# Output projection of an attention block: both column halves of Wo resident, the attention output read once in tiles of 128 tokens

**Profile.** How to read it: one execution, slowest core, us unless ns; L and a number is a source line. 1 busy time by engine, 2 the same in 40 slices (tenths; PEclk the granted TensorE clock), 3 DMA queues, 4 the chain that set the end, 5 groups by cost and what they waited for, 6 DMA issues and landing times.

```text
span 6912.4 us, 79636 instructions; the slowest of 8 cores (6883.5 to 6912.4 us)
## 1 busy us (share of the span) xinstructions
PE 5669.1 (82%) x30072; PEld 2853.4 (41%) x30072; DVE 1361.6 (20%) x2330; ACT 1687.6 (24%) x3084; POOL 55.2 (1%) x108
## 2 busy tenths in 40 slices
PE   1477887887887576999996899999999895989998
PEld 1223322322322235677664333333333234667765
DVE  3201211211211023111122321112221115111111
ACT  4132232232232111111112334333334301111111
POOL 0000000000000000000000000000000000000000
PEclk9988888888888788999998799999999997999999
DMA  6411111111111324666666200000000043666666
GB/s 199 118 27 28 27 26 31 26 23 32 25 23 23 72 81 101 161 153 154 149 161 154 63 14 7 16 14 14 14 14 7 7 115 69 153 157 156 154 151 144
DMA packets 1512815, 529.73 MB, mean 77 GB/s; under 512 B 1384182, under 2 KB 1474550, under 8 KB 1512444
## 3 DMA queue, kind: packets, MB, share of 16 engines
q1 hardware_dynamic: 1390332, 419.75, 26.1%
q10 hardware_dynamic: 107136, 69.22, 3.3%
q0 software_dynamic: 14976, 35.66, 2.9%
HBM read 474.19 MB, written 69.21 MB: 79 GB/s over the span
## 4 chain that ended last, share of the span: by engine, by line
PE 74%; DMA 13%; DVE 4%; ACT 4%; issue 3%; SPq 1%; ACTq 0%; DVEq 0%; POOLq 0%
PE pb L800 15%; PE pb L565 10%; PE pb L1063 10%; PE pb L1051 10%; PE pb L753 8%; DMA pool_b<-scr_wblk 5%; PE pb L1127 5%; PE pb L643 5%; PE pb L929 5%; PE pb L692 2%; DMA pool_f<-x 2%; DMA scr_wblk<-pool_b 1%; PE pb L762 1%; SPq L105 1%; ACT pool_f L828 1%
## 5 line engine op out<-in xcount | busy, mean ns | idle before, releaser
L800 PE MATMUL pb<-pool_f 128*65 128x512 f32 (+3 forms) x2560 | 1132.9, 572 | 0.0
L777 ACT ACTIVATE pool_f<-pb,tiny 128x512 f32<-128x512 f32 (+3 forms) x1280 | 755.5, 621 | 1356.9 <-PE pb L762 916.9
L1051 PE MATMUL pb<-arena_a,pool_b 128*128 128x256 bf16 x6144 | 737.7, 274 | 174.7 <-DMA pool_b<-scr_wblk 174.4
L565 PE MATMUL pb<-arena_a,pool_b 128*128 128x512 bf16 x3072 | 711.6, 391 | 157.3 <-DMA pool_b<-scr_whilo 157.3
L1127 PE MATMUL pb<-pool_b 128*128 128x512 bf16 x3072 | 689.8, 381 | 112.9 <-DMA pool_b<-scr_wblk 112.6
L1063 PE MATMUL pb<-arena_a,pool_b 128*128 128x256 bf16 x6144 | 735.0, 273 | 13.7 <-ACT pool_f L1140 13.3
L1051 PEld LDWEIGHTS pb<-arena_a,pool_b 128*128 128x128 bf16 x6144 | 601.3, 98 | 254.3 <-issue 182.7
L753 PE MATMUL pb<-pool_b 64*128 64x512 bf16 (+3 forms) x3840 | 693.1, 380 | 0.0
L1063 PEld LDWEIGHTS pb<-arena_a,pool_b 128*128 128x128 bf16 x6144 | 600.8, 98 | 88.3 <-issue 17.9
L800 PEld LDWEIGHTS pb<-pool_f 128*65 128x65 f32 x2560 | 322.6, 146 | 507.3 <-issue 487.3
L565 PEld LDWEIGHTS pb<-arena_a,pool_b 128*128 128x128 bf16 x3072 | 298.7, 100 | 558.9 <-issue 239.5
(11 more groups left out here) (84 smaller groups left out, 2662.8 us busy)
## 6 DMA issues: line engine op xcount, KB each, us to landing
pool_b<-scr_wblk SPq DMA_DIRECT2D x1152, 256.0 KB, 3.3
pool_f<-x SPq DMA_DIRECT2D x96, 512.0 KB, 4.5
pool_b<-scr_o SPq DMA_DIRECT2D x64, 512.0 KB, 5.6
pool_b<-scr_whilo SPq DMA_DIRECT2D x96, 256.0 KB, 4.0
scr_wblk<-pool_b ACTq DMA_DIRECT2D x72, 256.0 KB, 2.6
scr_whilo<-pool_b ACTq DMA_DIRECT2D x64, 256.0 KB, 3.1
scr_o<-pool_b ACTq DMA_DIRECT2D x128, 128.0 KB, 1.7
y<-pool_f ACTq DMA_DIRECT2D x32, 512.0 KB, 3.6
```

What stands on the lines that cost most here:

```text
L565: e.matmul(o, l, r, start=st, stop=sp)),
L777: e.activation(d, s_, AF.Exp, bias=bc)),
L800: e.matmul(o, l, r, start=st, stop=sp)),
L1051: e.matmul(o, l, r, start=st, stop=sp)),
```

**Old kernel.**

| | us |
|---|---|
| time before, median of 2 runs | 7019.87 (6917.66 and 7122.09) |
| the profiled execution's own time | 6913.95 |
| its span on the slowest core (core 7) | 6912.4 |
| TensorE (PE) busy, all stages | 5669.1 |
| matmuls of the projection (L929), busy, both sequences | 340.6 |
| TensorE idle just before them, all ended by a DMA of o | 30.1 |

**Reference program.**

```python
xn = layernorm(x)
q, k, v = heads(xn @ Wq + bq), heads(xn @ Wk + bk), heads(xn @ Wv + bv)   # 16 heads of 64
o = softmax(causal(q @ k.T / 8)) @ v
y = o @ Wo + bo                          # 2048 x 1024 @ 1024 x 1024: the stage that changes
s = layernorm(y) * gamma + beta
g = silu(ffn(xn))                        # ffn: (silu(xn @ wg.T) * (xn @ wu.T)) @ wd.T, hidden 3072
out = x + s * g
```

**Change tried.** Wo is loaded once per sequence, in full width: its high and low parts are 2 MB each and fill 8192 columns of `pool_b` each. The two halves of the columns become the inner loop, under a loop over 16 tiles of 128 tokens; each tile of o is loaded once, high and low 256 KB each, into two slots. The first matmul of every group waits for both parts of Wo. The matmuls, their shapes, their number and the bias additions are the same; their order is another.

```diff
-        ofm_hi = [PB[:, 4096:6144], PB[:, 6144:8192]]
-        ofm_lo = [PB[:, 8192:10240], PB[:, 10240:12288]]
-        woh = PB[:, 12288:16384]
-        wol = PB[:, 16384:20480]
+        ofm_hi = [PB[:, 0:1024], PB[:, 1024:2048]]
+        ofm_lo = [PB[:, 2048:3072], PB[:, 3072:4096]]
+        woh = PB[:, 4096:12288]
+        wol = PB[:, 12288:20480]
...
+        w1 = w.dma("sync", woh[:, :].rearrange("p (dc j) -> p dc j", dc=8),
+                   A(scr_whilo, 6 * D * D, [[D, 128], [128 * D, 8], [1, D]]),
+                   waits=wo_cons0, sem=ld_wo)
...
-        for oh in range(2):
-            w1 = w.dma("sync", woh[:, :].rearrange("p (dc j) -> p dc j", dc=8),
-                       A(scr_whilo, 6 * D * D + oh * 512,
-                         [[D, 128], [128 * D, 8], [1, 512]]),
-                       waits=wo_cons + whl_all, sem=ld_wo)
...
-            for tg8 in range(8):
-                sl8 = tg8 % 2
-                l1 = w.dma("sync",
-                           ofm_hi[sl8][:, :].rearrange("p (dc j) -> p dc j", dc=8),
-                           A(scr_o, (b * D) * T + tg8 * 256,
-                             [[T, 128], [128 * T, 8], [1, 256]]),
-                           waits=ofm_slot_cons[sl8], sem=ld_ot[sl8])
...
-                for t4 in range(2):
-                    tt = tg8 * 2 + t4
-                    bank = pb[tt % 4]
...
+        for tt in range(16):
+            sl8 = tt % 2
+            l1 = w.dma("sync",
+                       ofm_hi[sl8][:, :].rearrange("p (dc j) -> p dc j", dc=8),
+                       A(scr_o, (b * D) * T + tt * 128,
+                         [[T, 128], [128 * T, 8], [1, 128]]),
+                       waits=ofm_slot_cons[sl8], sem=ld_ot[sl8])
...
+            for oh in range(2):
+                bank = pb[(tt * 2 + oh) % 4]
...
+                                    l=OX[:, dc * 128:(dc + 1) * 128],
+                                    r=WX[:, dc * 1024 + oh * 512:dc * 1024 + (oh + 1) * 512],
...
+                                   waits=([l1, l2, w1, w2] + pbk_cons[(tt * 2 + oh) % 4])
+                                   if first else [w1 if not wo_lo else w2, ltok],
```

More of the change, by code:

```diff
@@ L342, in build_program @@
     lrow_cons = [[], []]
+    wo_cons0 = []
     for b in range(B_PER_CORE):
@@ L884, in build_program @@
             bc_toks.append(cts)
+        w1 = w.dma("sync", woh[:, :].rearrange("p (dc j) -> p dc j", dc=8),
+                   A(scr_whilo, 6 * D * D, [[D, 128], [128 * D, 8], [1, D]]),
+                   waits=wo_cons0, sem=ld_wo)
+        w2 = w.dma("sync", wol[:, :].rearrange("p (dc j) -> p dc j", dc=8),
+                   A(scr_whilo, 7 * D * D, [[D, 128], [128 * D, 8], [1, D]]),
+                   waits=wo_cons0, sem=ld_wo)
         ofm_cons = []
-        wo_cons = []
         y_cons = {}
@@ new lines, in build_program @@
+        ofm_slot_cons = [[], []]
+        for tt in range(16):
[5 more added lines that the diff above has]
+                       waits=ofm_slot_cons[sl8], sem=ld_ot[sl8])
+            l2 = w.dma("sync",
+                       ofm_lo[sl8][:, :].rearrange("p (dc j) -> p dc j", dc=8),
+                       A(scr_o, ((B_PER_CORE + b) * D) * T + tt * 128,
+                         [[T, 128], [128 * T, 8], [1, 128]]),
+                       waits=ofm_slot_cons[sl8], sem=ld_ot[2 + sl8])
+            ofm_slot_cons[sl8] = []
+            for oh in range(2):
+                bank = pb[(tt * 2 + oh) % 4]
+                mmt = None
+                first = True
+                for OX, WX, ltok in (
+                        (ofm_hi[sl8], woh, l1), (ofm_hi[sl8], wol, l1),
+                        (ofm_lo[sl8], woh, l2)):
+                    lo_last = OX is ofm_lo[sl8]
+                    wo_lo = WX is wol
+                    for dc in range(8):
+                        mmt = w.op("tensor",
+                                   (lambda e, o=bank[:, 0:512],
+                                    l=OX[:, dc * 128:(dc + 1) * 128],
+                                    r=WX[:, dc * 1024 + oh * 512:dc * 1024 + (oh + 1) * 512],
+                                    st=first,
+                                    sp=(lo_last and dc == 7):
+                                    e.matmul(o, l, r, start=st, stop=sp)),
+                                   waits=([l1, l2, w1, w2] + pbk_cons[(tt * 2 + oh) % 4])
+                                   if first else [w1 if not wo_lo else w2, ltok],
+                                   inc=c_te)
+                        first = False
+                pbk_cons[(tt * 2 + oh) % 4] = []
+                ofm_slot_cons[sl8].append(mmt)
+                ev = w.op("vector",
+                          (lambda e, tt=tt, oh=oh, s_=bank:
+                           e.tensor_add(s_tile(tt)[:, oh * 512:(oh + 1) * 512],
+                                        s_[:, 0:512],
+                                        bob[:, oh * 512:(oh + 1) * 512])),
+                          waits=[mmt, bc_toks[2]] + y_cons.get(tt, []),
+                          inc=c_ve)
+                pbk_cons[(tt * 2 + oh) % 4].append(ev)
+                y_cons.setdefault(tt, []).append(ev)
@@ L947, in build_program @@
+        wo_cons0 = [t for ts_ in ofm_slot_cons for t in ts_]
         suc = statc16[:, 0:16]
```

**Forecast.** The projection was taken as bound by TensorE once its operands are there, with DMA waits around the matmuls. Terms -27.7 - 3.6 + 10.2, about -21 us, taken from 6917.66 us, gave 6897 us, range 6872 to 7010 us.

**Effect.** Only undisturbed executions of the two kernels are compared, because others, at a lower granted clock on one die or both, ran up to 7835.45 us.

A forecast was written before the change was run, and what follows sets the result against it.

The forecast's parts named there:

- the sum of the prediction: Projection, both sequences: waits removed -27.7 us, restarts -3.6, longer starts +10.2, about -21 us, 0.3% of the time.
- the step that failed: Whole kernel: the gain of about 21 us taken from the lower earlier time, 6917.66 us, giving 6897 us.
- Its upper end: Whole kernel: range reaches 7010 us because the two times of before lie 204 us apart.
- The waits removed: Between the projection's column halves: DMA waits of 14.41 and 13.28 us both vanish, 27.7 us gained.
- The slow restart behind each wait: TensorE after each wait between halves: slow restart estimated at 1.8 us each, 3.6 us gained.
- The longer start: Before the projection's first matmul: 4.5 MB instead of 3 MB, 5.1 us more each, 10.2 us for both sequences.
- No new wait between tiles: Between tiles of o: nothing changes; two loads in sequence take 6.6 us, a tile's 48 matmuls 10.6 us.
- The way to a slower kernel that the forecast named: Tiles of o: eight cores' short runs slow each other, 1.9 us at each of 32 tiles, 61 us, ending at 6958.

**Why the sum of the prediction was right, and why its base was the step that failed.**

The prediction forecast a time of 6897 us: a gain of 21 us, taken off 6917.66 us, the lower of the two first times of the kernel before. The gain was right. The ratio of the two kernels' runs gives 22 us (14 to 30), and the median of the runs compared went from 6917.66 to 6893.36 us.

The step that failed is the last one, from the sum to a time. The time of before on record was the median of the two first times, 7019.87 us. Against it 6897 us stands for 123 us or 1.7% less, of which the sum explains 21 us; the other 102 us came from taking the lower time as the base, and no term of the sum stood for them. What the runs showed in place of 1.7% is 0.32% (0.2 to 0.43%). The lower time was a fair base for comparable runs, 6907.83 to 6925.98 us, but the forecast didn't say that its 6897 us holds for such runs alone. Its upper end, 7010 us, came from the same pair of times and says nothing of the change.

The mechanism was right. The main cause of the outcome is the wait between the two column halves. Before, the second half's 2 MB of weights could be loaded only after the last matmul of the first half, and TensorE stood still for 14.41 and 13.28 us. After, it doesn't stand still there at all: 768 matmuls run in one block of 167.98 and 167.53 us. Two runs show that the gain is this wait, with the slow stretch behind it, and not the halved reading of o. With the second half's weights in a buffer of their own, but o still read twice in the old tiles, the matmuls took 167.31 and 168.12 us in one block and the start 15.14 and 14.18 us. With the changed kernel's loops exchanged, so that o was read twice, the matmuls took 167.64 and 167.67 us.

Point by point, on core 7 where nothing else is said:

- **The waits removed, forecast 27.7 us.** Measured 27.7 us: nothing of them is left. On the eight cores they were 25.9 to 28.8 us. They could be taken whole because they lay on the one chain of the stage, and the layer norm behind it passes its end on: its first normalising step comes 20.7 us after the last matmul in both kernels.
- **The slow restart behind each wait, forecast 3.6 us for two, an estimate that came from no row.** The matmuls became 1.57 and 3.60 us shorter, 5.2 us together. About 4.4 us of that stood behind the two removed waits. This is an estimate from the granted clock in steps of 2 us behind them (0.50 and 0.64 in the first sequence; 0.50, 0.50 and 0.68 in the second), each step charged with what it lacks of 1.00. So the term was too small by 0.8 us. Most of the rest is the slow stretch behind the start, which stays; by the same estimate it was 0.6 us shorter after, both sequences together.
- **The longer start, forecast 10.2 us.** Measured 5.12 and 4.84 us, 9.96 together, but 9.7 to 17.3 us on the eight cores, 11.5 in the mean. That it came so near on core 7 is luck. The forecast divided 3 MB by the 10.16 us that the chain gives to the load of o, and that isn't the time of the 3 MB: from the first issue of weights to the last landing it was 13.28 us (2368.78 to 2382.06) before and 18.31 us (2372.58 to 2390.89) after. In proportion to 13.28 us, 1.5 MB more would cost 6.6 us; they cost 5.03. With only 2.5 MB ahead of the first matmul the start took 12.9 to 14.6 us on the eight cores.
- **The start has a second bound, which the forecast didn't see.** Twelve matmuls that spread three vectors over the partitions take 10.57 us at half clock. Before, they ended at 2381.41 us, just ahead of the last load at 2382.06, so adding bytes lengthened the start nearly in full. With 2.5 MB to load they are what ends the start, on core 3.
- **No new wait between tiles: right, by a sum that was too cautious.** It let the two loads of a tile follow one another, 6.6 us for 256 KB each in runs of 256 bytes. They overlap: one lands in a median of 3.6 to 3.7 us, and a pair in 4.1 to 4.2 us from its first issue. When a tile fed 24 matmuls instead of 48, 5.3 us, still no wait came between tiles on core 3, and 1.4 us in all at most on any other. The way to a slower kernel that the forecast named, a pair that takes 12.5 us, was therefore far off, and halving the reads of o (16.8 MB less from HBM) bought no time.

The short runs do cost the DMA engines something, only not the kernel. The kernel before moved 79 GB/s at a DMA share of 0.28 in the second block of matmuls, mostly in runs of 512 bytes, and the changed kernel with its loops exchanged 94 GB/s at 0.44 in runs of 256 bytes. Divided by the share, that is 282 and 214 GB/s. The Trainium skill, page "DMA: Bandwidth & Descriptors", section Specifications, puts the smallest transfer for line rate at 512 bytes; the trace agrees in that the 256-byte runs moved a quarter less per share.

**What to carry to other kernels.**

When a stage walks over a resident operand in two parts that share a buffer, look in the chain for the gap between the parts: here it was worth its whole length, and it went away with a second buffer as with the whole operand resident, whether or not the streamed operand was read less often. The second buffer alone was the better bargain: its stage took 182.5 and 182.3 us on core 3, where the change took 188.6 and 189.9, because the start stayed short. Price the start at once, since a larger resident operand stands ahead of the first matmul: order its loads so that the first group waits only for what it uses, which took 4.6 to 8.9 us off each sequence of the changed kernel. When a forecast is turned into a time, say which of the times of before it starts from and for which runs it holds. Traffic saved under matmuls that wait for nothing brought no time here.

**What the runs showed of the hardware that was not expected.**

- An issue of a DMA takes longer when large ones are queued ahead of it. The issue of the first load of o on SyncE's queue took 2.0 to 3.1 us behind 2 MB of weights and 4.8 to 6.3 us behind 4 MB (kernels before and after, cores 3 and 7), where later loads of o with nothing ahead of them took 0.36 us. The issues of the second slot's loads are long too, 1.7 to 2.9 us behind 2 MB on core 7. What holds the issue isn't shown.
- Loads in flight together, each 256 KB in runs of 256 bytes, land in 3.7 us at 94 to 96 GB/s and a DMA share of 0.44 to 0.45; two such loads for every 5.3 us of matmuls left no gap on core 3.
